# The empty rows behind each expert's list: eight plain stores by SyncE in place of eight scatters by GpSimd

### What is the reference?

```
x = x + attention(layernorm(x))                        # 16 heads of 16, rope, 8 batches of 256 rows
x = x + cross_attention(ctx, ctx, layernorm(x), mask)   # 16 heads
x = x + moe(layernorm(x))                               # 8 experts, 256 -> 1024 -> 256, top 2 of a softmax

moe(x): h = gelu(x @ w1[e] + b1[e]);  y = h @ w2[e] + b2[e]
        out = sum over the two chosen e of gate[e] * y[e]
```

### What was edited?

The eight scatters of empty rows by GpSimd become eight plain stores by SyncE. For each expert SyncE loads the row number of partition 0 from `pad` into a register and stores the 128 rows of `empty` to the 128 rows from there on, which are the rows that the scatter wrote. The filling of `empty` stays with GpSimd as a piece "empty" of its own, in slot 287 in place of 306, and tells SyncE by the semaphore `s_blank`. The stores ("padded") stand in slot 305, behind the load of tile 8 and ahead of that of tile 9. The loads of all tiles from 7 on are put into slot 304 + j − 3 for tile j + 4: that of tile 7 goes from slot 303 to 304, those of tiles 9 and 10 from 307 and 308 to 306 and 307.

```diff
--- before.py
+++ after.py
@@ -178,7 +178,7 @@
         (296, "up_a", 2), (297, "up_b", 2), (297, "rows", 6), (298, "down_a", 1), (299, "up_a", 3), (299, "meta", 4),
         (300, "down_b", 1), (300, "moved_y", 1), (302, "xturn", 4), (302, "down_a", 2), (302, "w1t", 4),
         (302, "add", 1), (302, "down_b", 2), (302, "up_b", 3), (302, "meta", 5), (303, "moved_y", 2),
-        (303, "add", 2), (303, "rows", 7), (305, "rows", 8))
+        (303, "add", 2))
 
 STEADY, STEADY_AT = 3, 304
 
@@ -270,11 +270,10 @@
         for name, ahead in (("rows", 4), ("meta", 3), ("w1t", 2), ("xturn", 2), ("up_a", 1), ("up_b", 1),
                             ("down_a", 0), ("down_b", 0), ("moved_y", 0), ("add", 0)):
 
-            if j + ahead < N_TILES and (name != "rows" or j + ahead > EARLY + 1):
+            if j + ahead < N_TILES:
                 slots[STEADY_AT + j - STEADY].pieces.append((name, TILE, j + ahead))
-            if name == "rows" and j in (EARLY - 3, EARLY - 2):
-                slots[STEADY_AT + j - STEADY].pieces.append((name, TILE, j + 3))
-    slots[POS[CROSS, B - 1] * H + LAG + 46].pieces.append(("padded", CROSS, B - 1))
+    slots[POS[CROSS, B - 1] * H + LAG + 27].pieces.append(("empty", CROSS, B - 1))
+    slots[STEADY_AT + 1].pieces.append(("padded", CROSS, B - 1))
     return [slots[at] for at in range(first, last)]
 
 
@@ -456,7 +455,7 @@
 
         self.s_out = [sem(f"stored_out{i}") for i in range(2)]
         self.s_dve, self.s_pool = sem("dve_chain"), sem("pool_chain")
-        self.s_route_const, self.s_empty, self.s_bias = sem("route_consts"), sem("empty_rows"), sem("b1_turned")
+        self.s_route_const, self.s_blank, self.s_empty = sem("route_consts"), sem("blank_made"), sem("empty_rows")
         self.s_exp_in, self.s_exp = sem("route_exp_in"), sem("route_exp")
         self.s_chosen, self.s_place, self.s_before = sem("chosen"), sem("places"), sem("counts_before")
         self.s_listed = [sem(f"listed{b}") for b in range(len(BATCH_ENDS))]
@@ -612,6 +611,12 @@
                     sp.wait_ge(m.b_full[u % B_RING], u // B_RING + 1)
                     sp.wait_ge(m.s_values, len(ORDER) * H - P_RING // 2)
                 sp.dma_start(m.w2_sb[:, n, :, :], w2[n].rearrange("(p c) d -> p c d", c=FC)).then_inc(m.s_w2, 16)
+            elif name == "padded":
+                sp.wait_ge(m.s_blank, 1)
+                sp.wait_ge(m.s_routed, 2)
+                for e in range(E):
+                    row = sp.value_load(m.pad[0:1, e:e + 1], min_val=0, max_val=E * REGION - P)
+                    sp.dma_start(ordered[bass.ds(row, P), :], m.empty).then_inc(m.s_empty, 16)
             elif name == "rows":
 
                 if n == 0:
@@ -1469,17 +1474,12 @@
                 out=ordered, out_offset=bass.IndirectOffsetOnAxis(ap=m.place[:, k, t:t + 1].bitcast(U32), axis=0),
                 in_=m.xs[:, m.tile_at(t), :], in_offset=None).then_inc(m.s_listed[b], 16)
 
-    def padded():
+    def empty():
 
         pool.wait_ge(*m.filled(("ot", CROSS, B - 1, T - 1)))
         then(pool.memset, m.empty, 0.0)
-        then(pool.iota, m.empty[:, D:D + 1].bitcast(I32), [[1, 1]], base=NT * P, channel_multiplier=1)
         pool.wait_ge(chain.sem, chain.n)
-        pool.wait_ge(m.s_routed, 2)
-        for e in range(E):
-            pool.indirect_dma_start(
-                out=ordered, out_offset=bass.IndirectOffsetOnAxis(ap=m.pad[:, e:e + 1].bitcast(U32), axis=0),
-                in_=m.empty, in_offset=None).then_inc(m.s_empty, 16)
+        pool.iota(m.empty[:, D:D + 1].bitcast(I32), [[1, 1]], base=NT * P, channel_multiplier=1).then_inc(m.s_blank, 1)
 
     def roots(k, n):
 
@@ -1528,8 +1528,8 @@
                 route_consts()
             elif name == "listed":
                 listed(n, piece[3])
-            elif name == "padded":
-                padded()
+            elif name == "empty":
+                empty()
             elif name == "meta":
                 pool.wait_ge(m.s_tile_rows[n % X_RING], 16 * (n // X_RING + 1))
                 pool.tensor_copy(m.list[:, n, 0:1].bitcast(I32), m.x_rows[n % X_RING][:, D:D + 1].bitcast(I32)).then_inc(m.s_meta, 1)
```

### What did one profiled run look like?

One profiled execution on the slowest core, in us unless ns is written; L12 is line 12 of the kernel. 1 busy time (PEld: TensorE's weight loads), 2 busy tenths in 40 slices (PEclk: granted clock), 3 DMA queues, 4 the chain that ended last, 5 costly groups with the idle time before them and its releaser, 6 DMA issues.

```text
span 707.3 us, 16309 instructions
## 1 busy us (share of the span) xinstructions
PE 664.6 (94%) x5099; PEld 519.4 (73%) x5099; DVE 481.5 (68%) x1319; ACT 431.8 (61%) x849; POOL 273.6 (39%) x597
## 2 busy tenths in 40 slices
PE   8887999999999999999989999986999999999996
PEld 4555576666766657666556688976999999999995
DVE  2496787685876887868872526245878787878781
ACT  3444657567575688778566587752656565656551
POOL 4233325354234455544274353563322222222322
PEclk9999999999999999999999999997999999999998
DMA  5545445544465454765587532222222222222212
GB/s 136 145 116 158 116 136 152 156 147 136 143 158 162 145 162 135 224 190 152 143 336 275 183 124 54 63 73 54 39 41 39 40 39 40 39 40 39 40 24 23
DMA packets 52381, 81.72 MB, mean 116 GB/s; under 512 B 9213, under 2 KB 41801, under 8 KB 51273
## 3 DMA queue, kind: packets, MB, share of 16 engines
q1 hardware_dynamic: 42441, 67.76, 33.0%
q0 software_dynamic: 7536, 10.69, 8.4%
q10 hardware_dynamic: 2320, 2.23, 0.9%
HBM read 54.80 MB, written 25.51 MB: 114 GB/s over the span
## 4 chain that ended last, share of the span: by engine, by line
PE 70%; POOL 9%; DVE 7%; issue 6%; ACT 4%; DMA 3%; SPq 1%; DVEq 0%; ACTq 0%; POOLq 0%
PE attention_psum L770 17%; PE attention_psum L777 15%; PE attention_psum L762 7%; PE attention_psum L712 6%; PE attention_psum L731 6%; PE attention_psum L810 4%; PE attention_psum L667 4%; PE attention_psum L656 4%; PE attention_psum L661 4%; POOL ordered_rows L1468 3%; DMA out<-over 2%; PE attention_psum L848 2%; DVE neg_max L1257 2%; ACT weights L953 1%; PE attention_psum L820 1%
## 5 line engine op out<-in xcount | busy, mean ns | idle before, releaser
L1257 DVE TENSOR_REDUCE neg_max<-attention_psum 128x2 f32<-128x512 f32 x256 | 165.3, 682 | 35.7 <-PE attention_psum L712 35.3
L939 ACT ACTIVATE weights<-attention_psum 128x512 f32<-128x512 f32 x256 | 147.3, 595 | 64.1 <-PE attention_psum L731 53.3
L770 PE MATMUL attention_psum<-over,v 128*128 128x128 f32 x1248 | 149.0, 278 | 8.9 <-DVE over L1309 8.8
L1026 ACT ACTIVATE weights<-attention_psum,b_sb 128x128 f32<-128x128 f32 x312 | 89.0, 369 | 111.8 <-PE attention_psum L770 111.8
L770 PEld LDWEIGHTS attention_psum<-over,v 128*128 128x128 f32 x1248 | 147.4, 194 | 12.0 <-DVE over L1309 9.9
L777 PE MATMUL attention_psum<-weights 128*128 x624 | 141.3, 379 | 0.1
L1547 POOL DMA_INDIRECT out<-over x39 | 63.1, 1618 | 182.5 <-DVE over L1326 175.0
L1309 DVE STREAM_TRANSPOSE over<-over 32x64 f32<-32x64 f32 x496 | 116.8, 236 | 15.5 <-DMA over<-ordered_rows 9.2
L777 PEld LDWEIGHTS attention_psum<-weights 128*128 128x128 f32 x624 | 115.7, 190 | 14.7 <-issue 0.4
L712 PE MATMUL attention_psum<-weights 99*128 99x256 bf16 x512 | 98.7, 275 | 7.1 <-DVE neg_max L1257 6.8
L731 PE MATMUL attention_psum<-weights 102*128 102x256 bf16 (+1 forms) x512 | 101.9, 273 | 2.2 <-ACT weights L939 1.2
(11 more groups left out here) (180 smaller groups left out, 769.0 us busy)
## 6 DMA issues: line engine op xcount, KB each, us to landing
parts<-weights SPq DMA_DIRECT2D x96, 128.0 KB
weights<-parts SPq DMA_DIRECT2D x64, 192.0 KB
weights<-parts SPq DMA_DIRECT2D x64, 128.0 KB
weights<-in_L_ffn_w SPq DMA_DIRECT2D x8, 1024.0 KB, 6.8
over<-ordered_rows SPq DMA_DIRECT2D x39, 136.0 KB, 2.1
weights<-parts SPq DMA_DIRECT2D x64, 64.0 KB
w_sb<-in_L_ffn_w SPq DMA_DIRECT2D x8, 512.0 KB, 3.8
weights<-in_L_ffn_w SPq DMA_DIRECT2D x8, 512.0 KB, 5.2
```

What stands on the lines that cost most here:

```text
L770: last = pe.matmul(m.hT_bank[j % 2][:, c * P:(c + 1) * P], m.w1t[j % 2][:, k, c * P:(c + 1) * P], m.xT[j % 2][:, k, :], start=(k == 0), st ...
L939: act.activation(m.p[:, u % P_RING, :], m.b_bank[u % B_RING], ACT.Exp, scale=SCALE[ORDER[u // H][0]]).then_inc(m.b_free[u % B_RING], 1)
L1026: last = act.activation(m.hidT[n % HIDDEN][:, c, :], m.hT_bank[n % 2][:, c * P:(c + 1) * P], ACT.Gelu, bias=m.b1_sb[:, bass.ds(gelu_expert ...
L1257: v.tensor_reduce(m.neg_max[:, :, h:h + 1], m.a_bank[u % A_RING].rearrange("p (t k) -> p t k", t=T), AXX, ALU.max, negate=True).then_inc(m ...
```

### How long did it take before?

| | us |
|---|---|
| median of 3 runs (708.71 to 710.58) | 708.97 |
| profiled execution | 709.13 |
| its span, first to last instruction | 707.3 |
| TensorE busy | 664.6 |
| VectorE busy | 481.5 |
| ScalarE busy | 431.8 |
| GpSimd busy | 273.6 |
| mean granted clock of TensorE | 0.988 |

### Did it help?

Run time went down by 1.6%.

The changed kernel takes 697.89 us (median of 4 runs, 697.36 to 698.48), the kernel before on the same chip 709.56 us (708.71 to 710.58): a ratio of 0.9835, 95% interval 0.9818 to 0.9852. The forecast was 697.7. The span of the profiled execution went from 707.3 to 696.0 us.

What follows compares the result with a forecast made beforehand. TensorE was taken to set the time, idling before tile 9 while GpSimd's empty-row scatters held up its rows. 709.13 − 11.27 + 0 (fill) + 0 (stores) = 697.9, or 697.7 us against the runs' median; range 696.6 to 700.4.

Steps and rivals of the forecast that it cites:

- The price of the hole: TensorE's idle gap before tile 9's up-projection, with the slow clock behind it, costs 11.27 us.
- The rows four ahead: Moving SyncE's tile loads to four tiles ahead leaves its instruction order the same: worth 0 by itself.
- The fill at 0: GpSimd's fill and iota in slot 287 take 0.8 us inside 1.75 us of idleness: cost 0.
- The stores: SyncE's eight plain stores start at about 441.8, 1.1 us apart, each landing in 2.5 us, the last at 453.1.
- the prediction's other estimate: Stores and GpSimd's list scatters would hold one another up by the completion-order rule, to about 455 us.
- The margin: Tile 9's rows land at 456.1, VectorE wants them at 470.56: 14.5 us to spare, 9.8 at the worst.
- Rival B: Stores run one behind the other, 3.6 us each; TensorE idles 2.7 us before tile 9: 700.4 us; chance 0.08.
- Rival C: Another wait of tile 9 takes the hole's place and the time stays, 707 to 711 us; chance 0.03.
- Rival D: Plain stores land later than the scatters did, break-even 4.4 us each; 731.6 us at 7.2 us each; chance 0.03.
- so it may stay: In the 2.7 us hole before tile 9, TensorE's clock may stay at 1.00, giving 700.4 us.
- the slice at about 495 us: Claimed as the only slice of the second half in which TensorE's granted clock is not at the top.

Runs made afterwards that it cites:

- the filled hole: Kernel before with 38 unread matmuls put into TensorE's hole ahead of tile 9's up-projection, the wait staying: 706.59 us, ratio 0.9952.
- the slots alone: Kernel before with only the slots of the tiles' loads moved, GpSimd still scattering the empty rows in slot 306: 707.95 us, ratio 0.9988.
- the one-by-one run: Changed kernel with SyncE waiting for each store's landing before it issues the next: 699.23 us, ratio 0.9849.
- the 24 more stores: Changed kernel with 24 more plain stores to an unread tensor behind the eight, tile 9's load waiting for all: 708.12 us, ratio 0.9986.
- slots 305 and 304: Changed kernel, but GpSimd keeps the eight scatters, in slot 305 behind tile 4's add (703.28 us, 0.9913) or 304 ahead of tile 3's (704.0 us, 0.9928).

### Why was the prediction right?

- **The price of the hole.** 11.27 us by the distance between two starts, 11.28 measured. Its parts were 8.77 + 2.35 + 0.15; the filled hole gives 9.04 + 2.24.
- **The rows four ahead are null by themselves.** Shown by the slots alone: 0.9988 (0.9965 to 1.001).
- **The fill at 0.** Shown: 0.5 us inside idleness. It was costed right, but its weight was put too low: that the fill moves is what lets the stores be early. With it left behind tile 5's add, 8.4 of the 11.3 us stay.
- **The stores.** Expected from 441.8 at 1.1 us each, landed at 453.1, tile 9's load at 454.0; measured from 442.7 at 1.16 us each and the load at 453.66. Start and interval were a little short (the 0.9 us are the first register load and address), the landing a little long: 1.8 us as the one-by-one run shows, not the scatter's 2.5. With all eight landed by about 452.8, they were not held up to the 455 of the prediction's other estimate. The 2.3 us by the fit in the Trainium skill, "DMA: Bandwidth & Descriptors", section "Anatomy of one DMA — SWDGE (gpsimd) path", are for a transfer that GpSimd issues; SyncE's store took 1.8 us.
- **The margin.** Expected 14.5 us, measured 14.9 by adding stores until VectorE waited: the load started 0.3 us earlier than expected.
- **Rival B** (stores one behind the other, with 3.6 us each) is out: they overlap, and even forced one by one they take 2.75 us each and fit. **Rival C** has no support: nothing else waited within the 11.28 us. **Rival D**'s break-even, tile 9's load at about the old 477.6, is borne out by the 24 more stores. Counted from tile 7's down-projection, the load comes at 5.14 us there and at 6.26 us before, 1.1 us earlier, and the hole is 1.1 us shorter (7.64 against 8.77).
- **One step of rival B failed**: "so it may stay", of the clock behind a hole of 2.7 us. The holes of 3.43 and 3.90 us both cost the slow clock, so a hole just beyond 2.7 us might too; 2.7 itself was not tried. It carried no weight in the forecast's 697.7, but the upper end of the range, 700.4, rests on it, and it made the expectations for slots 305 and 304 come out too low (700.5 against 703.28, 702.5 against 704.0).
- **A small misreading**: the slice at about 495 us is not the only one of the second half below the top. The last slice stands at 8 as well, and it still does in the kernel after, so it has nothing to do with the hole.

### What carries over to other kernels?

Ask of a wait not only which transfer ends it, but what stands ahead of that transfer in its issuer's queue: the same eight scatters cost 11.3, 5.3 or 5.8 us by their slot, and eight quick plain stores cost 8.4 us when the small fill ahead of them stayed in the wrong place. A queue that stands idle in a wait (SyncE for 38.7 us) is the place for such work, and how much it bears can be measured by adding to it until the consumer waits. Price a hole of TensorE by the distance between two starts around it, not by its idle time: the slow clock behind it was 1.5 to 3.0 us on top in the six traces with holes of 3.4 to 8.8 us.

### What did the runs show of the hardware that was not expected?

- The clock's fall can come when TensorE is already at work again. After holes of 3.43 and 3.90 us it fell 0.7 us and 1.2 us behind the first matmul, and the group of 32 took 5.47 and 5.46 us in place of 3.73.
- The price of the slow clock differs between executions, and not by the length of the hole: 5.23 us for the group with only the slots changed (hole 8.79 us), 6.08 us before (8.77 us), 6.68 us with 24 more stores (7.64 us). What differs is how long the clock stays at 0.50 behind the first matmul. In the same order, the window in which it rises is:

```profile
487.00:488.00 1.00, 1.00 (x9) 1.00 (x9) 0.94 (x4) 0.00 (x0) 1.00 (x3) 0.83 0.00 0
488.00:489.00 1.00, 1.00 (x8) 1.00 (x8) 0.94 (x5) 0.88 (x4) 0.00 (x0) 0.75 0.88 97
487.00:488.00 1.00, 1.00 (x7) 1.00 (x7) 0.95 (x5) 0.00 (x0) 0.00 (x0) 0.58 0.00 0
```

  That puts the rise at 487.3, 488.5 and 487.8, so 2.9, 4.7 and 6.0 us behind the first matmul (484.41, 483.76, 481.83). Half of each is 1.5, 2.4 and 3.0 us, which is what the groups take beyond 3.73 us. Why the clock rises sooner in one than in another is open.
- A plain store to HBM of 128 rows of 1,088 B, issued by SyncE one at a time, lands in 1.8 us (median of eight, 1.7 to 3.3). A load of the same rows takes 2.1 and a scatter by GpSimd 2.5 (medians). SyncE issues one in 1.16 us with its address in a register, and in 0.95 us with a register load but a fixed address.
